# A product of ones ahead of each transposed score product of attention 2, and the small rows of the first loads counted in a later group

## What was changed

From unit 14 (counted from 0) to unit 31, each of the four `b_exp` steps of a unit first multiplies a bf16 tile of ones by ones, 128 rows by 512 columns, into its first bank. It does this behind the wait for the banks and ahead of the wait for the row; the score products then start the bank anew, so nothing of it is left in the result. That is 18 x 4 = 72 more products. The eleven small loads (ten rows, the pad lengths) stay where they are on the queue but count in `w_bias`; the first projection now waits for wq and wk alone, and `p_null` on VectorE (and the first `a_xb` on GpSimd) for the rows and `bias0`.

```diff
+ALONE_FROM = 14
...
             load(SECOND, "w_second")
             for n, c in ROWS:
-                sp.dma_start(r[n][:, :], t["row_" + n].broadcast_to([P, c])).then_inc(S["w_second"], 16)
-            sp.dma_start(pli[:, :, :], t["pl"].rearrange("p (a b) -> p a b", a=2)).then_inc(S["w_second"], 16)
+                sp.dma_start(r[n][:, :], t["row_" + n].broadcast_to([P, c])).then_inc(S["w_bias"], 16)
+            sp.dma_start(pli[:, :, :], t["pl"].rearrange("p (a b) -> p a b", a=2)).then_inc(S["w_bias"], 16)
             load(BIAS, "w_bias")
...
                 if u == q == 0:
-                    pe.wait_ge(S["w_second"], 16 * (len(SECOND) + len(ROWS) + 1))
+                    pe.wait_ge(S["w_second"], 16 * len(SECOND))
...
             def b_exp(u, m_):
                 h = m_ // 2
                 dst = [fresh(("B.st", u, m_, c)) for c in range(2)]
+                if u >= ALONE_FROM:
+                    mm(dst[0][:, :], oneb[:, :], oneb[:, None, :].broadcast_to([P, 4, P]), start=True, stop=True,
+                       skip_group_check=True)
                 pe.wait_ge(S["T_mrow"], 16 * (u + 1))
...
             def p_null():
-                dve.wait_ge(S["w_second"], 16 * (len(SECOND) + len(ROWS) + 1))
+                dve.wait_ge(S["w_second"], 16 * len(SECOND))
+                dve.wait_ge(S["w_bias"], 16 * (len(BIAS) + len(ROWS) + 1))
...
             def p_bias():
-                dve.wait_ge(S["w_bias"], 16 * len(BIAS))
+                dve.wait_ge(S["w_bias"], 16 * (len(BIAS) + len(ROWS) + 1))
...
             def a_xb(b):
                 if b == 0:
                     pool.wait_ge(S["x_in0"], 32)
-                    pool.wait_ge(S["w_second"], 16 * (len(SECOND) + len(ROWS) + 1))
+                    pool.wait_ge(S["w_bias"], 16 * (len(BIAS) + len(ROWS) + 1))
```

## What the kernel has to compute

```python
def _L2_xattn_ref(x, context, w_qkv, w_proj, b_proj):      # 16 heads of 8, 8 batches of 256 tokens
    qkv = (x @ w_qkv.T).reshape(B, N, 3, H, D).transpose(2, 0, 3, 1, 4)
    ...
    k = jnp.concatenate([extra_k, k], axis=2)               # 256 context keys, 256 own keys
    v = jnp.concatenate([extra_v, v], axis=2)
    attn = jnp.einsum('bhnd,bhmd->bhnm', q * scale, k)
    attn = jax.nn.softmax(attn, axis=-1)
    out = jnp.einsum('bhnm,bhmd->bhnd', attn, v)
    ...
    return out @ w_proj.T + b_proj
...
x = x + _L0_xattn_ref(_layernorm(x), ctx, Wq, Wkv, null_kv, Wout, ln_scale, ln_bias)
x = x + _L0_ffn_ref(...)
x = x + _L1_xattn_ref(...); x = x + _L1_ffn_ref(...)
x = x + _L2_xattn_ref(_layernorm(x), ctx, ...)
x = x + _L2_ffn_ref(...)                                    # 8 experts of 512, 2 of them for each token
x = x + _L3_xattn_ref(...); x = x + _L3_ffn_ref(...)
```

## Where the time went without the edit

| | |
|---|---|
| median of 3 runs | 1145.56 us (1144.83 to 1150.35) |
| the profiled execution, its own time | 1136.97 us |
| its span | 1135.2 us |
| PE busy | 1058.0 us (93%) |
| DVE, ACT, POOL busy | 742.5, 644.2, 294.6 us (65%, 57%, 26%) |
| mean granted TensorE clock | 0.967 of full |
| chain that ended last | PE 73%, DVE 10% |

### Its profile

The page is one execution under the profiler, slowest core; times in us unless marked ns, Lnnn a source line. Parts: engine busy times, 40 slices in busy tenths (PEclk is TensorE's granted clock), DMA queues, the critical chain, the costliest instruction groups (busy, mean ns, idle before and its releaser), DMA issues.

```text
span 1135.2 us, 25222 instructions
## 1 busy us (share of the span) xinstructions
PE 1058.0 (93%) x8956; PEld 823.4 (73%) x8956; DVE 742.5 (65%) x1787; ACT 644.2 (57%) x1397; POOL 294.6 (26%) x384
## 2 busy tenths in 40 slices
PE   5999999999999999999999969979789898999998
PEld 4777787777776677776656535878678787778897
DVE  3776869768786777886898854633285467866342
ACT  1443445565446764535687646734347776787753
POOL 0233423322231211323111050040240006512244
PEclk9999999999999999999998876989899999999999
DMA  8500000000000000000000014668664431000000
GB/s 292 163 1 1 2 20 1 20 1 11 2 2 11 21 2 11 2 1 11 12 11 11 11 38 153 202 222 274 243 234 147 163 123 33 20 11 2 11 10 10
DMA packets 43178, 71.40 MB, mean 63 GB/s; under 512 B 6768, under 2 KB 30384, under 8 KB 42800
## 3 DMA queue, kind: packets, MB, share of 16 engines
q1 hardware_dynamic: 41008, 65.59, 17.9%
q0 software_dynamic: 2048, 4.20, 1.2%
HBM read 60.39 MB, written 9.18 MB: 61 GB/s over the span
## 4 chain that ended last, share of the span: by engine, by line
PE 73%; DVE 10%; issue 4%; ACT 3%; DMA 3%; SPq 3%; another core or an unknown queue 2%; POOL 1%; POOLq 0%; ACTq 0%; DVEq 0%
PE bank L1394 6%; PE bank L1262 5%; PE bank L1166 4%; PE bank L974 4%; PE bank L921 4%; PE bank L905 4%; PE bank L963 3%; PE bank L1131 3%; DVE nm_sb L1990 3%; PE bank L1272 3%; PE bank L1016 3%; PE bank L1110 3%; PE bank L1151 2%; PE bank L919 2%
## 5 line engine op out<-in xcount | busy, mean ns | idle before, releaser
L1990 DVE TENSOR_REDUCE nm_sb<-bank 128x1 fp32r<-128x512 f32 x256 | 160.4, 682 | 52.0 <-PE bank L1131 40.8
L1594 ACT ACTIVATE pb_sb<-bank 128x512 f32<-128x512 f32 x256 | 138.7, 601 | 57.9 <-PE bank L1151 49.9
L2296 POOL TENSOR_TENSOR ps_sb<-pb_sb 128x512 f32<-128x512 f32 x64 | 82.5, 1290 | 178.2 <-ACT pb_sb L1479 94.6
L1262 PE MATMUL bank<-xgT_sb,stream_sb 128*128 128x128 f32 x736 | 99.1, 288 | 12.6 <-ACT xgT_sb L1633 11.5
L2111 DVE SCALAR_TENSOR_TENSOR hb_sb<-bank,stream_sb,gl_sb 128x128 f32<-128x128 f32 x184 | 54.7, 345 | 77.5 <-ACT gl_sb L1642 73.1
L1262 PEld LDWEIGHTS bank<-xgT_sb,stream_sb 128*128 128x128 f32 x736 | 91.8, 202 | 17.1 <-issue 11.0
L2259 POOL TENSOR_SCALAR rt_sb<-mv_sb 128x2 f32<-128x2 f32 (+1 forms) x64 | 12.3, 192 | 342.3 <-DVE mv_sb L2022 132.7
L1479 ACT ACTIVATE pb_sb<-bank 128x512 f32<-128x512 f32 x128 | 69.6, 597 | 47.0 <-PE bank L963 46.3
L1825 DVE TENSOR_REDUCE raw_sb<-bank 128x2 f32<-128x512 f32 x128 | 81.5, 683 | 22.4 <-PE bank L932 22.0
L1642 ACT ACTIVATE gl_sb<-bank,stream_sb 128x128 f32<-128x128 f32 x184 | 56.4, 364 | 62.9 <-PE bank L1262 46.3
L1394 PE MATMUL bank<-fw_sb,hb_sb 128*128 128x128 f32 x576 | 77.3, 278 | 0.9 <-ACT hb_sb L1723 0.6
(11 more groups left out here) (325 smaller groups left out, 2527.9 us busy)
## 6 DMA issues: line engine op xcount, KB each, us to landing
stream_sb<-in_experts SPq DMA_DIRECT2D x46, 772.0 KB
ctxT_sb<-in_ctxT SPq DMA_DIRECT2D x16, 256.0 KB, 2.8
slots_in<-on_sb SPq DMA_DIRECT2D x2, 1472.0 KB, 9.9
xg_sb<-slots_in SPq DMA_DIRECT2D x46, 64.0 KB
slots_out<-yt_sb SPq DMA_DIRECT2D x46, 64.0 KB
fw_sb<-in_fw SPq DMA_DIRECT2D x6, 384.0 KB
ctxN_sb<-in_ctxN SPq DMA_DIRECT2D x8, 256.0 KB, 2.7
x_sb<-in_x SPq DMA_DIRECT2D x8, 128.0 KB, 5.8
```

The lines of the kernel that those rows point to most:

```text
L1262: m = mm(dst[:, (2 * k + i) * P:(2 * k + i + 1) * P], stream[:, a % NW, at + f * P:at + (f + 1) * P], xgT[:, a % NW, :], start=(k == i == ...
L1594: f(pb2[:, n % 3, c, :], tile(("B.st", u, m_, c))[:, :], ACT.Exp, scale=SC2).then_inc(S["B_p"], 1)
L1990: v.tensor_reduce(nm[:, u % 2, n % 2, at:at + 1], tile(("B.score", u, n, c))[:, :], AX.X, ALU.max, negate=True).then_inc(S["B_mx"], 1)
L2296: g.tensor_tensor(ps0[:, q, :, :], pb[:, :, 0, :], pb[:, :, 1, :], ALU.add).then_inc(S["L_xb"], 1)
```

## A guess before measuring

TensorE was taken to set the pace where the change acts. Ones cost 9 us paid and return 14, net -5 us; the start gives -1: 1145.6 - 6 = 1139.5 us as the forecast states it, range 1129 to 1151.

## Timing with the edit

The edit cost 1.1% of the run time.

The changed kernel took 1160.8 us (median of 10 runs, 1151.8 to 1173.7), the kernel before 1144.9 us beside it (10 runs, 1136.1 to 1150.4). The ratio is 1.0113, with a 95% interval of 1.0074 to 1.0153: 8 to 18 us slower. The profiled execution took 1156.3 us with a span of 1154.5 us, against 1135.2 us of the profiled one before. That one was among the shorter executions before, so the two profiles stand 19 us apart where the medians stand 16 us apart.

What follows compares the result with a forecast made beforehand.

Steps and rivals of the forecast that it cites:

- That TensorE sets the pace in attention 2 and is at half clock for 51 us of it: Between 550 and 700 us TensorE sets the pace; its lowered clock amounts to about 51 us at the half level.
- One reading beside it: Between 550 and 700 us, narrow work on 32 rows and pauses of 2.5 to 3.9 us precede the clock's falls.
- The price of the ones: 72 added products of 512 columns, 0.24 us apart at full clock, cost 17 us; 8 hidden, 9 paid.
- The 8 us of hiding: Ones run ahead of the wait for the row of maxima, where weight loads idle 14.4 us; 8 of 17 us hidden.
- The return of 14 us: All 51 us at full clock would return 23 us; some pauses stay and VectorE is busy, so 14 us.
- The start: First projection, waiting 4.32 us for the last small row, begins sooner, but VectorE's null-key work waits for more: -1 us.
- The experts: The experts behind are fed by DMA at 80 to 90%, so they neither add nor return much.
- The strongest way to the other side: Clock falls in the pauses and stays low, products cost 0.43 us each, nothing returns: about 1155 us; slower overall given 0.20.

## Looking back

### Why the prediction was wrong

The forecast was 1139.5 us, 6 us faster; the kernel became 8 to 18 us slower. The main cause is the time that the 72 products of ones hold TensorE's stream: 23 us, of which the clock gave back about 12. With the ones alone in the kernel before the time went from 1142.2 to 1154.3 us (ratio 1.0128, 1.0078 to 1.0177). The regrouped loads lost some 7 us more.

- **That TensorE sets the pace in attention 2 and is at half clock for 51 us of it** held. It is also why the price of the ones is paid in full. One reading beside it did not hold for all falls: pauses of 2.5 us stood ahead of the long one alone.
- **The price of the ones, put at 17 us with 8 hidden, so 9 paid**, is the step that failed most. Each took 0.32 us from its start to that of the score product, not 0.24, and next to nothing was hidden; summed over the trace it is 23.4 us. The 0.24 us were read off two products of the same shape in a row. The ones stand ahead of narrow products on 32 rows: with 128 columns instead of 512 the distance was 0.16 us, which parts the 0.32 into 0.21 for the columns and 0.11 that goes with the change of shape. The Trainium skill, "TensorE: Matmul & The Clock Gate", Back-to-back issue gap, puts the gap of an isolated product of 512 columns at about 216 ns; the 0.21 us agree with it, and by it alone 72 would cost 15.6 us, an estimate that the trace corrects to 23.4.
- **The 8 us of hiding** were read from 14.4 us of idle weight loads ahead of the score products. With the ones in place these waits were still 15.1 us, with 11 us more for the ones, and the distance ahead of a score step grew by the full 0.32 us in the median. An idle time put down to issue, 0.5 us at a time and 30 times, was no wait for data that other work could fill.
- **The return of 14 us** was right in size: 51 us at half clock became 24 in the profile, and 13.2 us came back, by difference. With the ones alone the executions had 28 us less at half clock on average; over 23 executions of the kernel before, a us at half clock goes with 0.44 us of span, so that is 12 us.
- **The start, put at -1 us**, failed in sign. The regrouped loads alone took 1150.4 against 1142.2 us (ratio 1.0075, 1.0041 to 1.0109). The first projection did begin 3.7 us earlier, but the product that needs VectorE's null keys again started at 22.5 us. TensorE stood still for 5.3 us just ahead of it, where the pause of 4.3 us had stood ahead of the first projection, and the half clock behind the pause now fell on the projections behind the null product: the first scores came at 28.2 instead of 25.6 us. The forecast counted the time won and the later null keys, and not where the pause goes. Brought to equal clock by the 0.44 us, the regrouped loads cost nothing; the executions had 106 us at half clock against 92, and 15 x 0.44 = 6.6 us is the loss.
- **The experts, put at nothing**, rested on DMA at 80 to 90%; between 725 and 850 us it was 65 to 90%, and below 51% behind. The delay grew by 0.8 us there in the changed kernel, but by 9 us in the one profile with the ones alone, with 10 us more at half clock.
- **The strongest way to the other side** was forecast as a clock that stays low, with 9 us lost. Its own prices give more: 72 products at 0.43 us are 31 us, and the 9 are the price at full clock. The loss came while the clock in attention 2 was better than before, from the price that was taken too low.

Shown: the price of the products and its two terms, that next to nothing of it is hidden, and that it is more than the return. That the loads lose by the clock alone rests on the straight line. Not settled: why the loads have 15 us more at half clock. Their start explains only some 3 us of it: in the first 50 us the profile of the loads alone has 10.2 us at half clock, the changed kernel's 6.8, four others whose first projection waits as before 6.8 each, and the kernel before 3.4. The early first projection by itself gave a ratio of 1.0019 (0.9982 to 1.0056) and 10 us more at half clock, the later null keys by themselves 0.9971 (0.9937 to 1.0005) and 1 us more. Nor can the falls of the clock between 100 and 400 us be laid to the loads: two profiles with the loads as before have them too.

### What to carry to other kernels

A product put in to hold the clock up is paid where TensorE sets the pace: price it by the distance of starts at its own place in the order, the change of shape included, and against 0.4 us for each us at half clock that it can take away, not against the whole of it. Ones that stream little or come late gave back nothing measurable here (four executions and one trace of each). Before a transfer is moved out of a wait, see what the engine waits for next: here the pause moved behind the first work, the next result was no earlier (22.5 us), and the scores came 2.6 us later.

### What the runs showed of the hardware that was not expected

- The same work, at the same distances, fell to half clock in one execution and not in another. How far each profile lagged behind the one before at 100 us, and where it fell between 100 and 400 us: 0.8 us (ones alone), 1.1 (late null keys) and 2.3 (early projection): nowhere; 1.4 (128 columns, and ones from unit 26, both with the loads as before and no ones ahead of 540 us): at 267 and 369; 2.6 (the change): at 113, 270 and 372; 3.1 (loads alone): at 114 and 271. Each fall cost 1.6 to 2.5 us. The Trainium skill, "TensorE: Matmul & The Clock Gate", Part 1, says that the monitor of the clock does not restart with the kernel and that the same kernel varies from run to run; these profiles agree.
- So executions of one kernel spread by up to 2.5% on one core (1132 to 1161 us for the kernel before over 17 runs), most of it with their mean clock, and one profile can be 8 us off the median. Comparing spans at equal clock parted added work from clock better than the ratios did.
- The clock fell while TensorE had next to no pause. In the kernel before it fell near 596 and near 630 us with no pause over 0.5 us in the ten microseconds ahead, amid much narrow work on 32 rows; busy times of PE, PEld, DVE, ACT and POOL, clock, DMA:

```profile
590.00:640.00 50.00, 48.33 (x426) 28.89 (x425) 42.68 (x110) 34.86 (x79) 7.57 (x19) 0.86 0.03 7
```

- What such products give the clock depends on how many columns they stream and where: 72 products of 512 columns from unit 14 cut the half-clock time of attention 2 from 51 to 17 and 24 us, 24 of them from unit 26 left it at 51, and 72 of 128 columns at 55; without ones it was 51, 51, 51 and 55.
- The 0.11 us beside the columns is about the same at half clock. From the start of the ones to that of the score product passed 0.22 us with 128 columns and 0.55 with 512, against 0.11 and 0.43 for the columns at one a cycle, the pace that 384 columns in 0.16 us at full clock give.
